# Host layout of weights and biases, a later place for the rope tables, and four filter units in the setup, in a delta-rule attention and six local-attention layers

**Profile.** How to read it: one execution, slowest core, us unless ns; L and a number is a source line. 1 busy time by engine, 2 the same in 40 slices (tenths; PEclk the granted TensorE clock), 3 DMA queues, 4 the chain that set the end, 5 groups by cost and what they waited for, 6 DMA issues and landing times.

```text
span 784.5 us, 26783 instructions; the slowest of 8 cores (771.9 to 784.5 us)
## 1 busy us (share of the span) xinstructions
PE 705.3 (90%) x11072; PEld 548.7 (70%) x11072; DVE 518.5 (66%) x1012; ACT 486.8 (62%) x866; POOL 487.8 (62%) x497
## 2 busy tenths in 40 slices
PE   5889998999999999757989988999898999999876
PEld 3468887888888887335667766776666777767655
DVE  2577565566566433366778887787686788888951
ACT  2666554555555333325778886786666788887765
POOL 1377566455566322367977896687577788877730
PEclk9999998899999999989999999999898999999997
DMA  7700000000000000002334433233332353331230
GB/s 165 223 2 3 3 3 5 3 2 3 3 3 3 3 3 2 28 1 76 101 90 133 110 82 113 76 83 101 94 88 69 99 137 93 106 83 49 70 88 20
DMA packets 44528, 47.40 MB, mean 60 GB/s; under 512 B 17146, under 2 KB 28536, under 8 KB 44408
## 3 DMA queue, kind: packets, MB, share of 16 engines
q1 hardware_dynamic: 43208, 44.12, 21.1%
q10 hardware_dynamic: 1200, 1.57, 0.7%
HBM read 21.03 MB, written 0.26 MB: 27 GB/s over the span
## 4 chain that ended last, share of the span: by engine, by line
PE 68%; ACT 9%; issue 9%; POOL 5%; DVE 4%; SPq 3%; DMA 2%; ACTq 0%; POOLq 0%; DVEq 0%
PE banks L170 61%; PE banks L180 7%; ACT arena L1250 2%; DMA arena<-in_g_norm_weight 2%; POOL arena L883 1%; POOL arena L1477 1%; ACT arena L1279 1%; ACT arena L1301 1%; DVE arena L777 1%; ACT arena L683 1%; SPq L292 1%; ACT L1325 1%; DMA arena<-arena 1%; POOL arena L935 1%; POOL arena L1461 1%
## 5 line engine op out<-in xcount | busy, mean ns | idle before, releaser
L170 PE MATMUL banks<-arena 64*32 64x64 f32 (+7 forms) x10224 | 606.0, 254 | 51.8 <-issue 18.1
L170 PEld LDWEIGHTS banks<-arena 64*64 64x64 f32 (+3 forms) x10224 | 454.3, 137 | 167.6 <-issue 121.9
L180 PE MATMUL banks<-arena 128*128 128x128 f32 x848 | 121.0, 280 | 25.0 <-POOL arena L1484 9.6
L180 PEld LDWEIGHTS banks<-arena 128*128 128x128 f32 x848 | 96.9, 142 | 65.5 <-issue 27.7
L1477 POOL TENSOR_TENSOR arena<-arena 128x1024 f32<-128x1024 f32 x48 | 113.6, 2371 | 38.6 <-DVE arena L1343 22.5
L1484 POOL TENSOR_TENSOR arena<-arena 128x1024 f32<-128x1024 f32 x48 | 90.2, 1902 | 48.2 <-DVE arena L267 48.2
L883 POOL TENSOR_TENSOR arena<-arena 128x128 f32<-128x128 f32 x96 | 51.1, 535 | 80.3 <-DVE arena L777 74.4
L1243 ACT ACTIVATE arena<-banks 128x1024 f32<-128x1024 f32 x48 | 49.3, 1026 | 73.9 <-PE banks L170 73.9
L777 DVE SCALAR_TENSOR_TENSOR arena<-banks,arena 128x128 f32<-128x128 f32 x192 | 66.3, 349 | 38.7 <-ACT arena L683 28.9
L1343 DVE TENSOR_TENSOR arena<-banks,arena 128x1024 f32<-128x1024 f32 x48 | 58.6, 1221 | 36.5 <-ACT arena L1243 36.4
L1354 DVE TENSOR_TENSOR arena<-banks,arena 128x512 f32<-128x512 f32 x96 | 61.4, 682 | 5.2 <-ACT arena L1243 5.2
(11 more groups left out here) (109 smaller groups left out, 685.0 us busy)
## 6 DMA issues: line engine op xcount, KB each, us to landing
arena<-arena SPq DMA_DIRECT2D x144, 128.0 KB, 2.4
arena<-in_Wqkv SPq DMA_DIRECT2D x18, 512.0 KB, 4.6
arena<-arena SPq DMA_DIRECT2D x84, 64.0 KB, 2.1
arena<-in_Wo SPq DMA_DIRECT2D x6, 512.0 KB
arena<-in_W SPq DMA_DIRECT2D x6, 341.0 KB
arena<-in_Wv ACTq DMA_DIRECT2D x1, 768.0 KB, 10.6
arena<-in_Wg SPq DMA_DIRECT2D x1, 768.0 KB, 9.3
arena<-in_Wo SPq DMA_DIRECT2D x1, 768.0 KB, 9.4
```

The costliest lines, as they stand in the source:

```text
L170: return e.matmul(o, lhsT, rhs, start=start, stop=stop, skip_group_check=True)
L180: return e.transpose(o, i, mat["ident"][0:n, 0:n])
```

**Old kernel.**

| what | value |
|---|---|
| median of 3 runs | 784.92 us (781.53 to 795.04) |
| the profiled execution | time 786.33 us, span 784.5 us |
| cores | 771.9 to 784.5 us, granted clock 0.968 to 0.974 |
| PE busy, share of the span | 705.3 us, 90% |
| DVE, ACT, POOL busy | 518.5, 486.8, 487.8 us |
| chain that ended last | PE 68%, ACT 9%, issue 9%, POOL 5%, DVE 4%, SPq 3%, DMA 2% |
| DMA packets | 44528, of which 17146 under 512 B |
| item 0's taps: ACT L676 and L683, DVE L777 | mean 367, 363 and 349 ns |
| setup, 0 to 28.4 us | DMA engines busy 0.77 of it; PE 18.86, DVE 8.47, ACT 10.53, POOL 4.41 us busy |
| end of ScalarE's last instruction in the setup (a table load) | 27.24 us |

**Computes.**

```python
x = x + gated_delta_net(layernorm(x))          # q,k,v = silu(causal conv of 4 taps(x @ W)); 12 heads, keys 64, values 128
#   gk = -exp(A_log) * softplus(x @ Wgk + dt_bias); beta = sigmoid(x @ Wb + b_b)
#   per step: S = S*exp(gk); S += k (v - kS) beta; o = qS;   o = rmsnorm(o)*g_norm_weight * silu(x @ Wg); return o @ Wo
x = x + ffn_stack(layernorm(x))                # DEPTH = 6 layers, 16 heads of 64, window 32
#   x = local_attention(shift(x)) + x           with l2norm, q/k scales and rotary tables
#   xn = (shift(x) - mu)/sqrt(var + 1e-05)*g + bln
#   x = (a * gelu(gate)) @ W2 + b2 + x          with (a, gate) = split(xn @ W1 + b1)
```

**Patch.** Loads of the attention's weights are laid out on the host: w_gate, gate_bias, convs, Wo and the three projections come as one contiguous array each (Wqkv_g in three loads by group). The projections' loads are issued only once x has landed. The layers' biases and norm parameters come in one early load of all six layers, and a layer's `load_rest` has 2 loads in place of 13. Units 0 to 3 of item 0 are projected and given their taps within the setup. `first_tables` moves from round 6 to round 12, and there behind `decay_state`. UG_buf lies elsewhere in the arena, since FILT_buf and PART_buf are now written in the setup.

```diff
-        N_GATE, N_W1, N_W2 = 5, 3, 6
+        N_GATE, N_W1, N_W2 = 3, 3, 4
 ...
-            e.dma_start(w_gate[:, 0:GH], dram["Wgk"]).then_inc(sg("ld_gate"), 16)
-            e.dma_start(w_gate[:, GH:2 * GH], dram["Wb"]).then_inc(sg("ld_gate"), 16)
-            e.dma_start(gate_bias[0:1, 0:GH], dram["dt_bias"].unsqueeze(0)).then_inc(sg("ld_gate"), 16)
-            e.dma_start(gate_bias[0:1, GH:2 * GH], dram["b_b"].unsqueeze(0)).then_inc(sg("ld_gate"), 16)
+            e.dma_start(w_gate, dram["w_gate"]).then_inc(sg("ld_gate"), 16)
+            e.dma_start(gate_bias[0:1], dram["gate_bias"]).then_inc(sg("ld_gate"), 16)
 ...
-            for name, tile in (("conv_q", conv_q), ("conv_k", conv_k), ("conv_v", conv_v)):
-                e.dma_start(tile, dram[name].rearrange("(c p) k -> p c k", p=P)).then_inc(sg("ld_w2"), 16)
+            e.dma_start(convs, dram["convs"]).then_inc(sg("ld_w2"), 16)
             e.dma_start(w_g, dram["Wg"].rearrange("c (g n) -> c g n", g=NGRP)).then_inc(sg("ld_w1"), 16)
-            e.dma_start(w_o, dram["Wo"].rearrange("(h d) n -> d h n", d=GDV)).then_inc(sg("ld_w1"), 16)
+            e.dma_start(w_o, dram["Wo"]).then_inc(sg("ld_w1"), 16)
 ...
         def setup_loads_act(e):
-            for name, off, width in (("Wq", 0, 256), ("Wk", 256, 256), ("Wv", 512, 512)):
-                e.dma_start(w_all[:, :, off:off + width], dram[name].rearrange("c (g n) -> c g n", g=NGRP)).then_inc(sg("ld_w2"), 16)
+            e.wait_ge(sg("ld_x"), 16)
+            for g in range(NGRP):
+                e.dma_start(w_all[:, g, :], dram["Wqkv_g"][:, g, :]).then_inc(sg("ld_w2"), 16)
 ... setup_pe, behind the gates' matmuls, and in the loop over DT's tiles
-            keep_clock(e, 1, 3)
+            e.wait_ge(sg("ld_w2"), 16 * N_W2)
+            project_unit(e, 0, 0)
+            project_unit(e, 0, 1)
+            keep_clock(e, 3, 2)
             e.wait_ge(sg("gk"), 2)
 ...
                 m.then_inc(sg("p_dt"), 1)
-            keep_clock(e, 0, 3)
+                if t < 2:
+                    project_unit(e, 0, 2 + t, [("v_taps", 0, 2 + 2 * t)])
+            keep_clock(e, 2, 2)
 ... setup_act, ahead of the wait for "cum", and in the loop over DT's tiles
+            e.wait_ge(sg("ld_w2"), 16 * N_W2)
+            for k in range(2):
+                last_tap(e, 0, k)
+                third_tap(e, 0, k)
             e.wait_ge(sg("cum"), 1)
 ...
+                if t < 2:
+                    last_tap(e, 0, 2 + t)
+                    third_tap(e, 0, 2 + t)
 ... setup_dve
             e.wait_ge(sg("gk_r"), 1)
+            e.wait_ge(sg("ld_w2"), 16 * N_W2)
             for t in range(NTILE):
 ...
+                add_tap(e, 0, t, 0)
+                add_tap(e, 0, t, 1)
 ... load_rest
-                for i, (r0, nr) in enumerate(FF_TILES):
-                    e.dma_start(W["w2"][0:nr, i, :], dram["W2"][ly, r0:r0 + nr, :]).then_inc(s, 16)
-                    e.dma_start(W["b1"][0:nr, i:i + 1], dram["b1"][ly, r0:r0 + nr].unsqueeze(1)).then_inc(s, 16)
-                    e.dma_start(W["b1"][0:nr, 3 + i:4 + i], dram["b1"][ly, FF + r0:FF + r0 + nr].unsqueeze(1)).then_inc(s, 16)
-                e.dma_start(W["b2"], dram["b2"][ly].unsqueeze(1)).then_inc(s, 16)
-                e.dma_start(W["ln"][:, 0:1], dram["ln_g"][ly].unsqueeze(1)).then_inc(s, 16)
-                e.dma_start(W["ln"][:, 1:2], dram["ln_b"][ly].unsqueeze(1)).then_inc(s, 16)
+                e.dma_start(W["w2"], dram["W2"][ly]).then_inc(s, 16)
 ... early_loads
+            e.dma_start(biases, dram["biases"]).then_inc(sg("ld_tables"), 16)
 ...
         def first_tables(e, i, *banks):
-            if i == 2:
+            if i == NITEM - 4:
                 prepare(e, 0)
 ... delta_pe (units 0 to 3 and the filling behind them; delta_act and delta_dve likewise for their taps)
             for n in range(NITEM + 2):
-                project_unit(e, n, 0, [("v_taps", n - 1, 14)])
+                if n:
+                    project_unit(e, n, 0, [("v_taps", n - 1, 14)])
                 output_pe(e, n - 5, [("p_ks", n - 4, 1)])
-                filling(e, n, 0)
+                if n:
+                    filling(e, n, 0)
 ... delta_pool
                 add_parts(e, n, 1)
-                first_tables(e, n - 4)
                 add_parts(e, n, 2)
 ...
                 decay_state(e, n - 4, 1)
+                first_tables(e, n - 4)
                 spread_beta(e, n)
 ... arrays
+    a["Wqkv_g"] = np.concatenate([attn[n].reshape(DIM, NGRP, -1) for n in ("Wq", "Wk", "Wv")], 2)
+    a["convs"] = np.concatenate([attn[n].reshape(-1, P, TAPS) for n in ("conv_q", "conv_k", "conv_v")]).transpose(1, 0, 2)
+    a["w_gate"] = np.concatenate([attn["Wgk"], attn["Wb"]], 1)
+    a["gate_bias"] = np.concatenate([attn["dt_bias"], attn["b_b"]])[None]
+    a["Wo"] = attn["Wo"].reshape(GH, GDV, DIM).transpose(1, 0, 2)
```

More of the change, by code:

```diff
@@ L194, in build @@
         weights = [{"qkv": arena.take(3 * INNER), "out": arena.take(8, DIM), "w1": arena.take(2 * FF), "w2": arena.take(3, DIM),
-                    "ln": arena.take(2), "b1": arena.take(6), "b2": arena.take(1), "rope": arena.take(4, NBLK, DH)}]
+                    "rope": arena.take(4, NBLK, DH)}]
+        biases = arena.take(DEPTH, 9)
         rope0, qk_scale, mask_f = arena.take(4, NBLK, DH), arena.take(2, DH), arena.take(2, 2 * WIN)
@@ L204, in build @@
         w_all = arena.take(NGRP, UNITS * P)
-        conv_q, conv_k, conv_v = arena.take(6, TAPS), arena.take(6, TAPS), arena.take(12, TAPS)
+        convs = arena.take(24, TAPS)
+        conv_q, conv_k, conv_v = convs[:, 0:6, :], convs[:, 6:12, :], convs[:, 12:24, :]
         w_g = arena.take(NGRP, GRP * GDV)
@@ L219, in build @@
         S_buf, SD_buf = [arena.ring(NGRP, 2, GDV) for _ in range(2)], arena.ring(NGRP, 2, GDV)
-        UG_buf = Arena(arena_t, COLS, arena.at).ring(2, GH, CHUNK)
         FILT_buf = arena.ring(3, UNITS, TILE)
@@ L231, in build @@
         YH_buf = {lv: arena.ring(1, GRP, CHUNK) for lv in range(1, LEVELS)}
+        UG_buf = Arena(arena_t, COLS, arena.at).ring(2, GH, CHUNK)
         V_buf, RHS_buf, U_buf = arena.ring(3, GRP, GDV), arena.ring(1, GRP, GDV), arena.ring(2, GRP, GDV)
@@ L308, in setup_pool @@
             e.memset(eps_all, LN_EPS)
+            e.memset(xn[:, 0:HALO], 0.0)
             e.memset(one_row, 1.0).then_inc(sg("one"), 1)
-            e.memset(xn[:, 0:HALO], 0.0)
             e.memset(qkmul[:, :, 0, 0, :], GDK ** -0.5)
@@ L950, in build @@
         weights.append({"qkv": late.take(3 * INNER), "out": late.take(8, DIM), "w1": late.take(2 * FF), "w2": late.take(3, DIM),
-                        "ln": late.take(2), "b1": late.take(6), "b2": late.take(1), "rope": late.take(4, NBLK, DH)})
+                        "rope": late.take(4, NBLK, DH)})
         QT_buf = late.ring(2, 8, BLK)
@@ L989, in layer_of, with bias_of @@
             return weights[k // NBLK % 2]
+        def bias_of(k):
+            b = biases[:, k // NBLK]
+            return {"b1": b[:, 0:6], "b2": b[:, 6:7], "ln": b[:, 7:9]}
         def lo_hi(z):
@@ L996, in cols @@
             return slice(b * BLK + shift, (b + 1) * BLK + shift)
-        LOADS_REST = 14
+        LOADS_REST = 3
         def load_part(e, ly, i):
@@ L1025, in load_out @@
                     after(e, "v_fin", NBLK * (ly - 1) - 1)
-                e.dma_start(weights[ly % 2]["out"], dram["Wo2"][ly].rearrange("(g p) n -> p g n", p=P)).then_inc(sg(f"ld_rest{ly % 2}"), 16)
+                e.dma_start(weights[ly % 2]["out"], dram["Wo2"][ly]).then_inc(sg(f"ld_rest{ly % 2}"), 16)
         def load_rest(e, ly):
@@ L1309, in scale_x @@
                 after(e, "p_g", k - 1)
-                e.activation(XN, bank(3, X_TURNED)[:, 0:BLK], ACT.Identity, scale=W["ln"][:, 0:1], bias=W["ln"][:, 1:2]).then_inc(sg("a_xn"), 1)
+                e.activation(XN, bank(3, X_TURNED)[:, 0:BLK], ACT.Identity, scale=bias_of(k)["ln"][:, 0:1], bias=bias_of(k)["ln"][:, 1:2]).then_inc(sg("a_xn"), 1)
         def guess_stat(e, k, *banks):
@@ L1329, in gelus @@
                 for i, (r0, nr) in enumerate(FF_TILES):
-                    m = e.activation(G[0:nr, i, :], bank(3, GATES)[0:nr, i * BLK:(i + 1) * BLK], ACT.Gelu, bias=layer_of(k)["b1"][0:nr, 3 + i:4 + i])
+                    m = e.activation(G[0:nr, i, :], bank(3, GATES)[0:nr, i * BLK:(i + 1) * BLK], ACT.Gelu, bias=bias_of(k)["b1"][0:nr, 3 + i:4 + i])
                 m.then_inc(sg("a_gelu"), 1)
@@ L1426, in gate @@
                 for i, (r0, nr) in enumerate(FF_TILES):
-                    m = e.scalar_tensor_tensor(out=G[0:nr, i, :], in0=bank(3, UP)[0:nr, i * BLK:(i + 1) * BLK], scalar=layer_of(k)["b1"][0:nr, i:i + 1],
+                    m = e.scalar_tensor_tensor(out=G[0:nr, i, :], in0=bank(3, UP)[0:nr, i * BLK:(i + 1) * BLK], scalar=bias_of(k)["b1"][0:nr, i:i + 1],
                                                in1=G[0:nr, i, :], op0=ALU.add, op1=ALU.mult)
@@ L1433, in finish @@
                 freed(e, NSTEP, banks)
```

(75 more changed lines are left out.)

**Predicted.** The prediction took three stretches to matter: the setup, item 0 paced by VectorE's taps, and the rope tables' stall. Gains of 2 + 4.3 + 8 + 0.5 = 14.8 us off 784.92 gave about 770 us, range 764 to 778.

**After the run.** The kernel now needs 1.1% less time.

The changed kernel takes 776.11 us (median of 5 runs, 775.17 to 778.27), the kernel before 784.92 us in the same five rounds: ratio 0.9892, 95% interval 0.9867 to 0.9917. In some executions the cores of one die run at a lower clock, and all ratios here leave such slow runs out. The gain is 8.8 us where 14.8 were forecast.

What follows compares the result with a forecast made beforehand.

Steps and rivals of the forecast that it cites:

- the rope tables' new place: Delta stage: moving the tables from the seventh round to the thirteenth, where GpSimd has room, gains 8 us.
- count of the matmuls missing from two stretches of 20 us: Delta stage around the seventh round's tables: 162 matmuls missing at 18.4 per us are 8.8 us, stall included.
- the norm would start 2 us sooner: Setup: mats and x have the DMA engines to themselves, so the layer norm starts some 2 us sooner.
- no load would end the setup any more: Setup: its end is set by ScalarE, done at 27.24 before, instead of by the load of g_norm_weight.
- 2 us would be gained: Setup: 2 us gained in all, with the added taps counted as falling partly in idle gaps.
- the added taps: Setup: ScalarE gains eight taps of about 0.36 us and VectorE eight of 0.35 us, partly in idle gaps.
- strongest way to the other side: Projection weights land late, TensorE idles and loses its clock, setup loses 8 us; tables stall the thirteenth round: 789 us.
- a stall by the tables in round 12: Delta stage, thirteenth round: the tables stall it as they did the seventh, so their move gains nothing.
- The first item's four filter units: Item 0, paced by VectorE's taps: four units moved into the setup save 4.3 us.
- The 0.5 us for fewer loads in the layers: Later layers: eleven fewer loads each, mostly hidden behind compute, gain 0.5 us.

**Why the prediction was right in its direction, within its range by luck, and 6 us too low.**

The main cause of the measured gain is the rope tables' new place. Made by GpSimd in round 6 of the delta stage, they held up a part sum that TensorE needed; TensorE paused 2.4 us and ran at 1.2 instead of 2.4 GHz (granted clock 0.50) for 14 to 17 us on every core. The prediction took 8 us for this. With the tables moved alone, the stage up to the second norm became 8.5 us shorter and the kernel took 779.46 against 788.26 us. The prediction's count of the matmuls missing from two stretches of 20 us (8.8 us) came close, with some fortune: from 60 to 260 us, stretches of that length at full clock hold between 318 and 386 matmuls in the two traces. An estimate from the clock is firmer: half of 14 to 17 us, and the 1.8 us by which the pause exceeds the 0.6 us that the engine waits for VectorE nearby when the tables are elsewhere, make 8.6 to 10.3 us. GpSimd's own time, 4 us, would have given half.

The Trainium skill, "TensorE: Matmul & The Clock Gate", part 1, says that the throttled state is the default and that activity lifts it. By that rule a pause costs more than its own length, and round 6 agrees: the half clock is recorded from the pause or its end on, for 13.7 or 17.1 us.

The main cause of the shortfall is the setup. The prediction said that the norm would start 2 us sooner, that no load would end the setup any more, and that 2 us would be gained. The setup ended at 35.7 instead of 26.7 us in the mean of the cores, 9.0 us lost. Two steps failed.

The larger is a wait that the sum left out. I weighed the added taps against idle time but not the new wait ahead of them: all three projection loads had been moved behind x and then stood in the way of TensorE, ScalarE and VectorE in the middle of the setup. They landed at 22.6 us, and TensorE stood idle from 15.4 us. In the kernel before they were on their way at 0.7 us and used only after the setup. From 5.3 to 22.7 us the DMA engines moved 4.9 MB (246 GB/s for 10.1 us, 327 for 7.3), of which the projections are 1.57: most of the rest belonged to Wg, Wo and the layers' first tables and weights, which the stalled work did not need.

The Trainium skill, "DMA: Bandwidth & Descriptors", "Queues, rings and completion order", has each DMA engine take turns between queues packet by packet. By that rule a load on a second queue gets a share of the engines for as long as the first has work, and the trace fits that: 1.57 of 4.9 MB.

The smaller is the norm's earlier start. x did land sooner (5.2 instead of 8.5 us), but ScalarE's first square of the norm started at 8.7 instead of 9.0 us: the loads' issue waited for x on ScalarE's own queue, so its table load started at 7.4 instead of 2.8 us (means of the cores). TensorE ran out of work, paused 0.3 to 1.7 us ahead of the turned tokens, where the kernel before has no pause, and fell to half clock from 12.4 to 16.3 us on. With the four filter units put back into round 0 and the loads left late, only the two cores that kept the full clock gained the forecast 2 us (24.6 and 24.7 us); the six that fell to half clock ended the setup at 27.4 to 29.4, and the mean was 27.7. That the short pause brings the half clock there is not shown: one of the two cores that kept the full clock had paused 1.3 us.

With the projections' loads issued at the start and all else as changed, TensorE had no gap in the setup and no half clock behind its first rise, the setup ended at 29.4 us, and the kernel took 770.52 us. So neither the load order alone (27.7) nor the work alone (29.4) costs the 9 us; the wait of one for the other does. The prediction named this as its strongest way to the other side and priced the setup's loss at 8 us; 9.0 came. It joined it to a stall by the tables in round 12, which did not come. Its 789 us for both together is slightly off by its own terms: 784.92 + 8 - 4.3 - 0.5 is 788.

The first item's four filter units moved into the setup were forecast at 4.3 us. Putting them back lengthens the delta stage from 279.2 to 284.2 us: 5.0 us, close.

The 0.5 us for fewer loads in the layers is too small to be settled: that part alone gave a ratio of 0.9994 (0.9962 to 1.0027).

One gain was not in the sum at all: the layers' part of the span is 4.4 us shorter. It comes from no part of the change as such but from the length of TensorE's program, which became 23 recorded instructions shorter ahead of the layers (fewer fillers, one wait more). With 24 instructions added back and the same columns computed, the layers' part rose from 454.1 to 461.0 us and the time from 776.19 to 781.53. Without this gain the time would have been some 780 us (776.1 + 4.4), 10 us above the forecast and outside its range of 764 to 778: that the range held is luck. The sum of what was measured: +9.0 for the setup, -8.5 for the tables, -5.0 for the units, -4.4 for the layers, together -8.9, against 9.3 in the spans and 8.8 in the medians.

The size of the shortfall depends on the set of runs. The changed kernel repeated (776.11 and 776.19 us), but the kernel before took 784.92 us in the first set and 787.97 in the other, so the gain is 8.8 us in one and 11.8 in the other, against 14.8 forecast.

**What to carry to other kernels.**

Before work is moved ahead of a barrier, list what each piece of it waits for and when that lands; a load that ended in time for its old place can be the last to land for the new one. Before a wait is put on a queue, look at what else that engine does behind it. Price a pause of TensorE with the half-speed stretch behind it, from the granted clock and its length. When a stage changes that the edit did not touch, compare the pauses that wait for nothing by their number in the instruction stream, and shift the program by a few harmless instructions before crediting the edit.

**What the hardware showed that I had not expected.**

TensorE pauses of 1.4 to 6.4 us inside runs of matmuls, with no semaphore waited for, lie at fixed places of its program: apart from three that move with the program, all shared ones at 187 or 188 above a multiple of 256 recorded instructions, in programs of three lengths (22600, 22623 and 22624). Most boundaries show none. The page of the changed kernel has a queue that would fit:

```profile
q8 instruction: 88, 1.44, 0.8%
```

1.44 MB over the 22,600 recorded instructions of TensorE are 64 bytes each, and over 88 packets 16 KB, or 256 instructions. That this queue feeds TensorE, and that a late packet makes the pause, is worked out from these sizes and was not tested, nor whether the recording of the trace has a part in it. Why only some boundaries pause is open too.

The Trainium skill, "Runtime: NRT & Kernel Launch", "Instruction fetch mechanics", says that programs are refilled in 16 KiB blocks of 256 instructions and that crossing a boundary is mostly hidden. The block size agrees with the spacing here. If the pauses are these crossings, they are not always hidden: those over 1.4 us take 8.7 to 12.9 us of the layers, and a shift by 24 instructions was worth 6.9 us (461.0 against 454.1). The measurement decides.
